# The engines' loop over chunks of a small language-model tower, written out

## What was changed

`run_steps` calls the step function for n = 0 to 36 with plain numbers on every engine, so the loop, its register values and `stand_alone` with its semaphore are gone. The order of the work, the buffers and the counts that are waited for are the same.

```diff
--- before.py
+++ after.py
@@ -37,48 +37,36 @@
 class Chunk:
 
 
-    def __init__(self, offset, j=None):
-        self.par = offset % 2
-        self.quad = offset % 4
-        self.k = offset if j is None else 4 * j + offset
-        self.pair = offset // 2 if j is None else 2 * j + offset // 2
-
-
+    def __init__(self, k):
+        self.k = k
+        self.par = k % 2
+        self.quad = k % 4
+        self.pair = k // 2
 
 
 IDS_LAG, LAST_LAG = -2, 5
-LOOP_FROM, LOOP_TO = 10, 30
 
 
 def run_steps(engine, step):
 
-
-    def peeled(n):
+    for n in range(N_CHUNK + LAST_LAG):
         step(lambda lag: Chunk(n - lag) if 0 <= n - lag < N_CHUNK else None)
 
-    for n in range(LOOP_FROM):
-        peeled(n)
-    with engine.Fori(0, (LOOP_TO - LOOP_FROM) // 4) as j:
-        for s in range(4):
-            step(lambda lag: Chunk(LOOP_FROM + s - lag, j))
-    for n in range(LOOP_TO, N_CHUNK + LAST_LAG):
-        peeled(n)
-
 
 def is_first(c):
 
-    return isinstance(c.k, int) and c.k == 0
+    return c.k == 0
 
 
 def wait_past(engine, sem, count):
 
-    if not isinstance(count, int) or count > 0:
+    if count > 0:
         engine.wait_ge(sem, count)
 
 
 def at_most_all(count, per_chunk=1):
 
-    return min(count, per_chunk * N_CHUNK) if isinstance(count, int) else count
+    return min(count, per_chunk * N_CHUNK)
 
 
 def build_lm_tower(nc, ids, domain_map, emb_table, w_exp, w_proj, wq, wk, wv, wo, bo, wg, bg, we, be,
@@ -203,7 +191,6 @@
         s_consts, s_wexp, s_wproj, s_qkvw, s_wof, s_rows, s_columns = (
             sem(n) for n in ("consts_in", "wexp_in", "wproj_in", "qkv_weights_in", "wo_wffn_in", "bias_rows_in",
                              "columns_in"))
-        s_passed = sem("passed")
         s_setup_v, s_setup_g, s_setup_a, s_setup_p = (sem(n) for n in ("setup_vector", "setup_pool", "setup_act",
                                                                        "setup_pe"))
         v_diag_cleared, weights_hi, weights_lo = (sem(n) for n in ("v_diag_cleared", "weights_hi", "weights_lo"))
@@ -241,12 +228,6 @@
         ln_mr = [sem(f"ln{w}_mr_done") for w in (1, 2)]
         ln_shift = [sem(f"ln{w}_shift_done") for w in (1, 2)]
 
-        def stand_alone(engine, c):
-
-
-            if not isinstance(c.k, int):
-                engine.sem_inc(s_passed, 1)
-
         ids_by_chunk = ids.rearrange("(c p) t -> c p t", p=128)
         out_by_chunk = out.rearrange("(c t p) f -> c p t f", t=2, p=128)
         block = ctx.enter_context(nc.Block())
@@ -258,7 +239,6 @@
 
                 wait_past(sp, base_in[c.par], 32 * c.pair)
                 wait_past(sp, dom_in[c.par], 32 * c.pair)
-                stand_alone(sp, c)
                 sp.dma_start(id_sb[c.par][:, :], ids_by_chunk[c.k]).then_inc(ids_in[c.par], 16)
 
             load_ids(Chunk(0))
@@ -297,7 +276,6 @@
 
                 wait_past(pool, h1_saved, c.k - 1)
                 wait_past(pool, dom_cast, c.k - 1)
-                stand_alone(pool, c)
                 for t in range(2):
                     pool.indirect_dma_start(base[c.par][:, t, :], None, emb_table,
                                             bass.IndirectOffsetOnAxis(id_sb[c.par][:, t:t + 1], 0))\
@@ -456,7 +433,7 @@
 
                 act.wait_ge(v_done, c.k + 1)
                 wait_past(act, ctx_done, c.k - 1)
-                if isinstance(c.k, int) and c.k < 2:
+                if c.k < 2:
                     act.wait_ge(v_diag_cleared, 2 * c.k + 2)
                 for b in range(BLOCKS):
                     for u in range(4):
@@ -586,7 +563,6 @@
                     last = dve.bn_stats(L["raw"][p][:, t, :], src[:, t, :])
                 last.then_inc(ln_raw[w], 1)
                 dve.wait_ge(ln_raw[w], c.k + 1)
-                stand_alone(dve, c)
                 for t in range(2):
                     last = dve.bn_aggr(L["stat"][p][:, t, :], L["raw"][p][:, t, :])
                 last.then_inc(ln_stat[w], 1)
@@ -852,7 +828,6 @@
                 else:
                     pe.wait_ge(base_lo_saved, at_most_all(c.k + 3))
                     wait_past(pe, h2_saved, c.k - 1)
-                stand_alone(pe, c)
 
                 for b in range(BLOCKS):
                     cols = slice(t * TILE + b * BLOCK, t * TILE + (b + 1) * BLOCK)
```

## The program it belongs to

```python
base = emb_table[token_ids]; dom = domain_map[token_ids]
for d in range(8):                                  # 32 expanded features a domain
    corr = (base @ W_exp[d].T) @ W_proj[d].T
    out = out + 0.1 * corr * (dom == d)
...
h = tok(x)
h = h + attention(layernorm(h))    # 16 heads of 16, causal, every 4th position of the sequence
h = h + ffn(layernorm(h))          # tokens @ We + be, times the best of 8 gate probabilities
```

## Where the time went without the edit

| what | value |
|---|---|
| time, median of 3 runs (lowest to highest) | 595.5 us (594.78 to 598.19) |
| span of the profiled execution | 592.7 us, 20123 instructions |
| TensorE matmul (PE) busy | 542.9 us, 92% |
| TensorE weight load (PEld) busy | 504.3 us, 85% |
| VectorE (DVE) busy | 465.9 us, 79% |
| ScalarE (ACT) busy | 401.8 us, 68% |
| GpSimd (POOL) busy | 368.2 us, 62% |
| DMA queues that carry instructions | 1.15 MB in 70 packets and 0.14 MB in 17 |

### Profiler output for the unedited kernel

One profiled execution on the slowest core, in us unless ns is written; L12 is line 12 of the kernel. 1 busy time (PEld: TensorE's weight loads), 2 busy tenths in 40 slices (PEclk: granted clock), 3 DMA queues, 4 the chain that ended last, 5 costly groups with the idle time before them and its releaser, 6 DMA issues.

```text
span 592.7 us, 20123 instructions
## 1 busy us (share of the span) xinstructions
PE 542.9 (92%) x7370; PEld 504.3 (85%) x7370; DVE 465.9 (79%) x1120; ACT 401.8 (68%) x1066; POOL 368.2 (62%) x552
## 2 busy tenths in 40 slices
PE   2579999999999988999799997999979999999973
PEld 2468999999999978999699997999979999999863
DVE  3668879888888886888878885789858889888873
ACT  3249787777877773777767785777747877777841
POOL 5467876667766773667756665666646676644330
PEclk9799999999999997999999998999989999999998
DMA  5000001110111011010111101011100111100011
GB/s 166 18 20 21 20 20 38 38 38 29 29 38 30 27 40 35 22 37 20 39 39 37 34 24 39 20 38 37 38 22 20 37 38 38 37 20 20 19 38 35
DMA packets 20989, 20.08 MB, mean 34 GB/s; under 512 B 8740, under 2 KB 18854, under 8 KB 20902
## 3 DMA queue, kind: packets, MB, share of 16 engines
q1 hardware_dynamic: 15782, 10.36, 5.7%
q0 software_dynamic: 5120, 8.43, 5.1%
HBM read 10.39 MB, written 8.39 MB: 32 GB/s over the span
## 4 chain that ended last, share of the span: by engine, by line
PE 74%; DVE 11%; issue 8%; ACT 4%; POOL 2%; DMA 1%; DVEq 1%; POOLq 0%; ACTq 0%
PE ps L774 27%; PE ps L763 20%; PE ps L861 10%; PE ps L880 10%; PE ps L752 7%; ACT v_diag L463 4%; DVE ln_raw L586 2%; DVE out_sb L685 2%; DVE ctx_lo L578 2%; DVE h L612 1%; POOL base L302 1%; DVE scores L636 1%; DMA dom_int<-domain_map,id_sb 1%; DVE ln_stat L591 0%; PE ps L798 0%
## 5 line engine op out<-in xcount | busy, mean ns | idle before, releaser
L463 ACT ACTIVATE v_diag<-ps 32x128 f32<-32x128 f32 x512 | 137.2, 268 | 5.6
L358 POOL TENSOR_TENSOR shifted<-scores,score_max 128x512 f32<-128x512 f32 x64 | 67.1, 1049 | 45.1 <-DVE score_max L642 43.7
L302 POOL DMA_INDIRECT base<-emb_table,id_sb x64 | 66.4, 1038 | 30.3 <-issue 27.7
L410 ACT ACTIVATE xn<-h,ln_shift,ln_rstd 128x256 f32<-128x256 f32 x128 | 69.8, 597 | 7.8 <-POOL ln_shift L333 4.8
L306 POOL DMA_INDIRECT dom_int<-domain_map,id_sb x64 | 60.7, 949 | 19.5 <-issue 19.5
L323 POOL TENSOR_TENSOR ln_var<-ln_stat,eps 128x2 f32<-128x2 f32 x64 | 13.2, 207 | 95.2 <-DVE ln_stat L591 94.3
L880 PE MATMUL ps<-v_diag,probs_t 128*32 128x68 f32 x2048 | 70.3, 304 | 0.0
L861 PE MATMUL ps<-k_slots,q_t 64*32 64x128 f32 x2048 | 69.0, 272 | 0.1
L880 PEld LDWEIGHTS ps<-v_diag,probs_t 128*32 128x32 f32 x2048 | 60.9, 126 | 4.7 <-issue 0.3
L861 PEld LDWEIGHTS ps<-k_slots,q_t 64*32 64x32 f32 x2048 | 51.9, 106 | 11.5 <-issue 7.3
L417 ACT ACTIVATE base_hi<-ps 128x512 fp32r<-128x512 f32 x32 | 19.2, 599 | 59.5 <-PE ps L752 59.5
(11 more groups left out here) (122 smaller groups left out, 1893.3 us busy)
## 6 DMA issues: line engine op xcount, KB each, us to landing
out<-out_sb SPq DMA_DIRECT2D x32, 256.0 KB, 2.2
base<-emb_table,id_sb POOLq DMA_INDIRECT x64
dom_int<-domain_map,id_sb POOLq DMA_INDIRECT x64, 2.3
id_sb<-ids SPq DMA_DIRECT2D x32, 1.0 KB, 1.8
w_exp_sb<-w_exp SPq DMA_DIRECT2D x1, 256.0 KB, 2.8
w_proj_sb<-w_proj SPq DMA_DIRECT2D x1, 256.0 KB, 3.0
wq_sb<-wq SPq DMA_DIRECT2D x1, 256.0 KB, 2.8
wk_sb<-wk SPq DMA_DIRECT2D x1, 256.0 KB, 3.3
```

The costliest lines, as they stand in the source:

```text
L302: pool.indirect_dma_start(base[c.par][:, t, :], None, emb_table, bass.IndirectOffsetOnAxis(id_sb[c.par][:, t:t + 1], 0))\
L358: pool.tensor_tensor(shifted[t][:, :, :], scores[t][:, :, :], score_max[t][:, :].unsqueeze(2).to_broadcast([128, 16, BLOCK]), ALU.subtract ...
L410: last = act.activation(dst[p][:, t, :], src[:, t, :], ACT.Identity, scale=L["rstd"][p][:, t:t + 1], bias=L["shift"][p][:, t:t + 1])
L463: last = act.activation(v_diag[c.par][32 * u:32 * u + 32, :, b, u, 0:D_HEAD, :], ps_v[32 * b:32 * b + 32, :, 64 * u:64 * u + 64] .rearrang ...
```

## A guess before measuring

TensorE was taken to bound the kernel, busy 66.34 of 66.74 us in the loop's first four steps. Savings of 13.4 + 5 + 3.6 = 22 us gave 573.5 us, between 568 and 580.

## Measured

The kernel now needs 3.7% less time.

The written-out kernel takes 574.75 us in the median (570.93 to 575.14) against 595.14 us for the kernel before: a ratio of 0.963, 95% interval 0.960 to 0.966. The span of the profiled execution falls from 592.7 to 573.3 us.

What follows compares the result with a forecast made beforehand.

Steps and rivals of the forecast that it cites:

- The gaps: On TensorE at the four jumps between the loop's five passes: idle time without a releaser, 13.4 us together, goes entirely.
- The slow clock: TensorE's products right after each jump back, slowed by a lower granted clock: about 1.3 us for each of four, 5 us.
- The slower pace of loop steps: Loop steps take 16.69 us against 16.32 written out: at most 7 us over 20 steps, half counted, 3.6 us.
- The feared way to a slower kernel: Code executed once is supplied too slowly: a 3.35 us gap at each of 20 steps, 649 us; chance of slower 0.02.

## Afterwards

### Why the prediction was right

It said 573.5 us, between 568 and 580; 574.75 us was measured, a ratio of 0.963 (0.960 to 0.966) to the kernel before. **The main cause is TensorE's own jump back at the end of each pass of the loop.** Four jumps left TensorE standing for 13.4 us, and three of them were followed by products at a lower granted clock (0.50 to 0.80 over the K product), 5.9 us more. With the loop put back on TensorE alone, the 20 steps that had been in the loop took 345.91 us against 326.72 us written out, 19.2 us more, and the time was 591.65 us.

- **The gaps, forecast at 13.4 us, were right to the last tenth.** They were read as rows of the trace without a releaser, and all four went. The prediction named no cause beyond the jump. The runs did: in the kernel before, one packet of 16 KB of instructions starts 0.2 to 0.3 us after TensorE stops, and TensorE starts 2.8 to 3.3 us after it. With the loop kept and only the jump announced ahead of time, the last packet starts 1.3 to 1.4 us before TensorE stops, still 2.8 to 3.1 us before TensorE starts again; the gaps fell from 13.4 to 6.2 us together, and the time to 583.83 us. VectorE's jump, for which no packet moved, was short: with all engines but TensorE looped, their instruction queue moved no packet from 212 to 480 us, and VectorE stood about 0.4 us at each of its jumps. So the gap goes with the packet: TensorE's packets of instructions are of 16 KB (the other engines' queue moves packets of 8 KB), and its stall was 3.1 to 3.5 us for each jump where the last packet started behind the stop, 1.4 to 1.8 us where it started ahead of it. That the packet holds the instructions at the jump's target is the author's reading of these times; the trace does not tell what a packet holds.
- **The slow clock, forecast at 5 us, was 5.9.** The forecast took 1.3 us from the first edge's K product for each of four. After gaps of 3.52, 3.14 and 3.38 us the K product took 2.90, 2.35 and 1.94 us, where it takes 1.61 at a granted clock of 1.00; after the one of 3.35 us it took 1.66. The granted clock over the K product was 0.50, 0.65 and 0.80 in the three, and 1.00 in the fourth. With the products that follow, the first edge lost 2.8 us, two lost 1.5 to 1.6 and one nothing, so the sum came out near by luck. In the kernel with the announced jump, gaps of 1.4 to 1.8 us left it at 1.00, and this term was zero.
- **The slower pace of loop steps, forecast at 3.6 us, was 5.1, and the reason for halving it was wrong.** Seven us were possible from the difference between a loop step and a written-out one, and half was struck off because VectorE and ScalarE, without the gaps to catch up in, would be waited for more. The opposite happened: written out, TensorE waits for VectorE's ctx_lo (the low part of the attention result) in none of the 20 steps, and each step takes 16.34 us. The gaps had been hiding cost of VectorE's loop: the 7 us were read from the first pass, the only one with no gap ahead of it, while the step behind the one gap that left the clock up took 16.31 us. With VectorE alone looped, the 20 steps took 334.51 us, 7.8 us more than written out; with ScalarE, GpSimd and SyncE looped, 326.79 us, no more than written out. VectorE lies on a round trip with TensorE and ScalarE, and its stretch from gate_sum (in the gate) to the end of ctx_lo is 6.51 us long inside a pass against 6.31 written out. The idle semaphore increments make about half of that: put back alone in the written-out code, they make it 6.41 us, and the 20 steps were 1.7 us longer. Across each of its four jumps that stretch is 6.9 to 7.0 us long, as VectorE stands there for about 0.4 us. That the rest is the waits against register values is the author's estimate; it was not separated.
- **The terms do not simply add.** TensorE's loop alone costs 19.2 us and VectorE's alone 7.8, together 27.0; with both looped it is 24.4, most likely since VectorE catches up in TensorE's gaps.
- **The sum had no term for the stretches outside the loop.** The loop stretch gained 24.4 us where 22 were forecast. The profiled execution gave back 3.9 us in the first ten steps and 1.1 at the end, whose code did not change. That the forecast came out within 1.3 us is two misses which cancel, and so in part luck: a gain that was 2.4 us too small, and a start and an end that fell worse. With VectorE's idle increments put back alone, the kernel was 22.9 us faster than the kernel before that ran beside it, though its 20 steps are longer.
- **The feared way to a slower kernel did not come.** Code which is executed once might have been supplied too slowly, a gap at each of 20 steps, 649 us. Written out, TensorE takes 16.34 us a step, no matmul waits for "issue", and its instruction queue moves less than before (60 packets of 16 KB against 70). The other engines' queue moves 16 packets of 8 KB more, 33 against 17, with no wait of TensorE that follows from it.

### What to carry to other kernels

Look for waits without a releaser ("issue") on the engine that bounds the kernel, at a distance of one pass of its loop: here each was a jump back, whose last packet of instructions started 2.8 to 3.3 us before TensorE went on, and what followed three of the four ran at a lower granted clock too (0.50 to 0.80 over the K product), so that with TensorE alone looped 13.3 us of gaps cost 19.2 us. Writing out the loop on that engine took it all; where the code may not grow, announcing the jump took back 13 of 24 us in the loop stretch. The loops of three engines with slack cost nothing here (326.79 us for the 20 steps against 326.72), but one on a round trip with the bounding engine, VectorE's, showed in every pass (334.51 us).

### What the runs showed of the hardware

The loops of ScalarE, GpSimd and SyncE cost nothing (326.79 us for the 20 steps against 326.72), and in the kernel before the queue for the instructions of all engines but TensorE moved no packet at all from 212 to 498 us, while TensorE's (q8) went on with 40:

```profile
DMA packets 9256, 9.08 MB, mean 32 GB/s; under 512 B 4096, under 2 KB 8192, under 8 KB 9216
## 3 DMA queue, kind: packets, MB, share of 16 engines
q0 software_dynamic: 2560, 4.21, 5.3%
q1 hardware_dynamic: 6656, 4.21, 4.8%
q8 instruction: 40, 0.66, 1.0%
```

Four steps are about 1,840 matmuls and weight loads on TensorE (7,370 pairs in 32 steps), and 140 operations on VectorE (1,120 in 32 steps). So the short loop ran without packets and the long one with 40. That it is the length which decides was not shown; no run here tried a TensorE loop of another length.

The start of the kernel varies by 4 us on its own. The written-out kernel and the one with VectorE's idle increments put back have the same code up to step 10, and their K products of that step start at 157.47 and 153.59 us. What differs is the clock while the pipeline fills and TensorE still waits often; from 20 to 50 us, written out and then with the increments:

```profile
20.00:50.00 30.00, 21.88 (x181) 18.98 (x181) 17.61 (x39) 11.31 (x28) 14.51 (x21) 0.77 0.07 18
```

```profile
20.00:50.00 30.00, 19.96 (x195) 17.88 (x195) 19.01 (x43) 14.65 (x38) 17.20 (x24) 0.94 0.08 19
```

At a granted clock of 0.77 against 0.94 TensorE is busy longer and gets less done. Between two single profiles of this kernel a difference of 4 us in the span says little; the length of the 20 steps is a steadier measure (326.72 us written out, and 326.79 with the three loops that cost nothing).
